# Reordering the first loads of a vision-transformer layer: positions, embedding weights and the first patches on two queues

**Profile.** The page is one execution under the profiler, slowest core; times in us unless marked ns, Lnnn a source line. Parts: engine busy times, 40 slices in busy tenths (PEclk is TensorE's granted clock), DMA queues, the critical chain, the costliest instruction groups (busy, mean ns, idle before and its releaser), DMA issues.

```text
span 93.8 us, 2380 instructions; the slowest of 8 cores (92.6 to 93.8 us)
## 1 busy us (share of the span) xinstructions
PE 86.3 (92%) x872; PEld 47.7 (51%) x872; DVE 61.0 (65%) x203; ACT 45.3 (48%) x107; POOL 51.6 (55%) x71
## 2 busy tenths in 40 slices
PE   5993999999999999999999999999999999999910
PEld 5883998984553233425354555434433333438900
DVE  0149793776968896799408993695347655595690
ACT  0063647796987509257829313323931861420430
POOL 5045625406099997829550330879896789952000
PEclk9999999999999999999999999999999999999999
DMA  1779982000000000000000000000000000200002
GB/s 9 244 99 164 243 360 87 7 3 0 0 7 0 3 3 7 0 0 0 0 0 3 7 0 0 0 7 0 0 0 7 0 0 9 103 0 0 7 11 100
DMA packets 2093, 3.50 MB, mean 37 GB/s; under 512 B 417, under 2 KB 1314, under 8 KB 1954
## 3 DMA queue, kind: packets, MB, share of 16 engines
q1 hardware_dynamic: 1506, 2.87, 11.8%
q10 hardware_dynamic: 576, 0.48, 1.6%
HBM read 2.83 MB, written 0.52 MB: 36 GB/s over the span
## 4 chain that ended last, share of the span: by engine, by line
PE 71%; DVE 12%; DMA 8%; ACT 4%; issue 2%; DVEq 0%; ACTq 0%
PE hid L1279 23%; PE m L1298 14%; DMA xin<-in_patches 8%; PE py L1298 8%; PE m L1087 3%; DVE hg L937 2%; PE m L1249 2%; PE py L1338 2%; PE m L1338 2%; DVE h L838 2%; DVE res L1065 1%; PE m L1096 1%; PE hid L1125 1%; PE m L1238 1%; ACT xn L622 1%
## 5 line engine op out<-in xcount | busy, mean ns | idle before, releaser
L1279 PE MATMUL hid<-xs,w1f 64*64 64x512 f32 x256 | 33.3, 597 | 0.2 <-ACT rl L644 0.2
L479 POOL TENSOR_TENSOR hg<-rl,gt 128x512 f32<-128x512 f32 x21 | 26.5, 1276 | 11.9 <-ACT rl L644 7.9
L937 DVE SCALAR_TENSOR_TENSOR hg<-hid,nb,gt 128x512 f32<-128x512 f32 x35 | 25.3, 746 | 10.0 <-issue 4.4
L1298 PE MATMUL m<-hg,w2f 64*64 64x512 f32 x160 | 26.8, 592 | 0.0
L644 ACT ACTIVATE rl<-hid,per_row_sb 128x512 f32<-128x512 f32 x21 | 14.4, 683 | 16.9 <-PE hid L1279 16.9
L1279 PEld LDWEIGHTS hid<-xs,w1f 64*64 64x64 f32 x256 | 10.3, 133 | 16.7 <-issue 8.8
L1298 PE MATMUL py<-hg,w2f 64*64 64x512 f32 x64 | 16.4, 593 | 0.0
L1298 PEld LDWEIGHTS m<-hg,w2f 64*64 64x64 f32 x160 | 8.1, 133 | 8.3 <-issue 6.7
L527 ACT ACT_TABLE_LOAD x5 | 6.4, 1283 | 5.6 <-issue 5.6
L1087 PE MATMUL m<-ones 128*128 128x128 f32 x48 | 7.7, 322 | 1.0 <-POOL ones L344 1.0
L1298 PEld LDWEIGHTS py<-hg,w2f 64*64 64x64 f32 x64 | 5.7, 133 | 3.9 <-issue 3.4
(11 more groups left out here) (180 smaller groups left out, 127.4 us busy)
## 6 DMA issues: line engine op xcount, KB each, us to landing
w1f<-in_w SPq DMA_DIRECT2D x1, 1024.0 KB, 9.2
w2f<-in_w SPq DMA_DIRECT2D x1, 512.0 KB, 6.6
xin<-in_patches ACTq DMA_DIRECT2D x1, 256.0 KB, 3.4
pos_in_sb<-in_pos SPq DMA_DIRECT2D x1, 256.0 KB, 4.8
xin<-in_patches SPq DMA_DIRECT2D x1, 256.0 KB, 4.4
out<-res SPq DMA_DIRECT2D x1, 256.0 KB, 2.1
out<-res SPq DMA_DIRECT2D x2, 128.0 KB, 1.7
fixed_sb<-in_fixed ACTq DMA_DIRECT2D x1, 128.0 KB, 4.0
```

Source lines behind the costliest of these rows:

```text
L479: nc.gpsimd.tensor_tensor(hg[g % HRING][:, :], relued(g)[:, :], gt[k][n][:, :], ALU.mult).then_inc(gated_pool, 1)
L937: nc.vector.scalar_tensor_tensor(hg[g % HRING][:, :], hid[g % GROUP][:, :], nb1[:, c:c + 1], gt[k][n][:, :], ALU.max, ALU.mult).then_inc(g ...
L1279: last = nc.tensor.matmul(hid[(g + n) % GROUP][its, :], w1f[rows, columns], xs[k][rows, :], start=True, stop=True)
L1298: last = nc.tensor.matmul(y_banks[k][units][n * C:(n + 1) * C, :], w2f[rows, block_of(c)], hg[(g + n) % HRING][rows, :], start=first, stop ...
```

**Old kernel.**

| | before |
|---|---|
| time, median of 3 (lowest, highest) | 97.0 us (95.71, 98.59) |
| the profiled execution, time / span of its slowest core | 95.7 us / 93.8 us |
| busy: TensorE, VectorE, ScalarE, GpSimd | 92%, 65%, 48%, 55% |
| granted TensorE clock, mean by core | 0.987 to 1.000 |
| core 7: first embedding starts, second embedding starts | 4.45 us, 8.64 us |
| core 7: positions plus bias on GpSimd from, first addition on VectorE from | 5.83 us, 6.66 us |

**Task.**

```python
# x: (16, 1, 128, 512) -> 8x8 patches -> (16, 1024, 64)
h = patches @ W.T + b + pos_embed
# linear attention: k, v = per-head layernorm (unbiased deviation) of t = layernorm(h)
kv = einsum('bhnd,bhne->bhde', k, v) / N
h = h + (t @ kv + t)
# 16 experts, 64 -> 128 -> 64, top 2 of 16 gated by softmax
t = layernorm(h)
h = h + layernorm(t + moe(t)) * gamma + beta
```

**Modification.** Before, SyncE's queue held the embedding weights (`tok_w`, 96 KB) and then the positions (256 KB), and ScalarE's queue the first patches (256 KB) in one transfer. Now the positions stand alone in front on SyncE's queue, and ScalarE's holds the embedding weights and then the first patches in two transfers, of columns 0 to 255 and 256 to 511. TensorE waits for each half ahead of its four matmuls. The second patches, and ScalarE's further loads, wait for the second half.

```diff
-        loaded = [sem(f"loaded{k}") for k in range(B)]
+        first_loaded, second_loaded = [sem(f"first_loaded{half}") for half in range(2)], sem("second_loaded")
@@ block.sync
-            sp.dma_start(embed_w[:, EMBED:], tok_w[:, :]).then_inc(wt_in, 16)
             sp.dma_start(pos_in_sb[:, :], pos[:, :]).then_inc(pos_in, 16)
-            sp.wait_ge(loaded[0], 16)
-            sp.dma_start(xin[1][:, :], patches[1, :, :]).then_inc(loaded[1], 16)
+            sp.wait_ge(first_loaded[1], 16)
+            sp.dma_start(xin[1][:, :], patches[1, :, :]).then_inc(second_loaded, 16)
             sp.dma_start(kvaug[C:C + 1, :], kv_bias.unsqueeze(0)).then_inc(k_bias_in, 16)
             sp.wait_ge(pos_in, 16)
             sp.dma_start(w2f[:, :], w2[:, :]).then_inc(w2_in, 16)
@@ block.scalar
-            act.dma_start(xin[0][:, :], patches[0, :, :]).then_inc(loaded[0], 16)
-            act.wait_ge(loaded[0], 16)
+            act.dma_start(embed_w[:, EMBED:], tok_w[:, :]).then_inc(wt_in, 16)
+            for half in range(2):
+                act.dma_start(xin[0][:, half_of(half)], patches[0, :, half_of(half)]).then_inc(first_loaded[half], 16)
+            act.wait_ge(first_loaded[0], 16)
+            act.wait_ge(first_loaded[1], 16)
             act.dma_start(eye, eye_in[:, :]).then_inc(eye_loaded, 16)
@@ block.tensor
             def embed(k):
-                pe.wait_ge(loaded[k], 16)
                 pe.wait_ge(wt_in, 16)
                 pe.wait_ge(wsum_ready, 1)
+                if k == 1:
+                    pe.wait_ge(second_loaded, 16)
                 for half in range(2):
+                    if k == 0:
+                        pe.wait_ge(first_loaded[half], 16)
                     for i in range(HALF_PAIRS):
```

**Effect.** Change in run time: +5.3%.

| | before | after |
|---|---|---|
| time, median of 5 (lowest, highest) | 97.0 us (95.71, 98.59) | 100.89 us (100.39, 101.33) |
| the profiled execution, time / span of its slowest core | 95.7 / 93.8 us | 100.78 / 98.9 us |
| spans of the eight cores | 92.6 to 93.8 us | 95.2 to 98.9 us |
| TensorE busy | 92% | 90% |
| granted TensorE clock, mean by core | 0.987 to 1.000 | 0.979 to 0.996 |

The changed kernel is slower: ratio 1.053, 95% interval 1.046 to 1.060. Medians are of all executions, but a ratio leaves out those that fell into a slower state, which some executions of any kernel do, and so 1.053 is not 100.89 over 97.0. Core 7 is the slowest in both profiles, so it can be compared with itself.

What follows compares the result with a forecast made beforehand. The prediction took the landing of the second patches as the limit: 9.0 to 9.5 us instead of 8.6, with everything behind unchanged, so about +0.6 us gives 97.6 us, range 96.2 to 98.9.

Steps and rivals of the forecast that it cites:

- the path: First 13 us, slowest core: first patches, then second patches, then TensorE without a break; the second patches' landing is the limit.
- a term that was put at nothing: Positions brought forward: work with slack; VectorE's first addition may start about 1 us sooner, worth nothing.
- TensorE in order: Behind the second patches' landing: filler (2.23 us) unchanged, and everything after it is TensorE in order.
- The one term that the prediction did size: Second patches landing at 9.0 to 9.5 us instead of 8.6: +0.4 to +0.9, in sum about +0.6 us.
- the forecast's own addition, 5.2 + 3.8: First patches' second half lands near 5.2 (4.7 to 5.8), then second patches take 3.8 (3.6 to 3.9) us.
- the forecast for about 4.2: Positions, now first on SyncE's queue, land near 4.2 us, as swapping the loads should swap the landings.

**Why the prediction was wrong.**

**The main cause.** The changed kernel is 5.3% slower mainly because the fixed table (128 KB of masks and identities, `fixed_sb`, ScalarE's last early load) lands at 13.2 to 15.8 us instead of 8.5 to 10.7, beside the experts' weights (`w2` and `w1`, 1.5 MB, SyncE's queue) and no longer ahead of them, and TensorE waits for it on seven of the eight cores. On the slowest core that wait is 3.35 us, and the lower clock after it costs another 1.34. With w2 and w1 held until the table had landed, and all else of the change kept, the time was 96.62 us, 1.006 (1.001 to 1.010) of before.

**Where the step failed.** The failed step is the path, and a term that was put at nothing. The prediction took the landing of the second patches for the one limit and said that everything behind it was "TensorE in order". In order is not the same as ready. The first instruction behind the fillers waits for the fixed table, issued third on ScalarE's queue once the first patches are in. Before, that table landed 1.5 us ahead of its use on the slowest core (5.09 + 5.5 = 10.6, used at 12.10), and this margin was never read off the trace. The smallest margin was 0.1 us, on core 3. The change moved the landing on the slowest core by 5.2 us (issue 1.57 later, flight 3.6 longer) and the point where TensorE is ready for it by only 0.4.

**The positions.** The prediction called the positions, brought forward, work with slack that is worth nothing. That was right for VectorE and GpSimd. But the positions were also the gate of w2: SyncE waits for them before it sends 1.5 MB of weights. Landing at 5.7 us, they had held w2 back until 0.63 us after the table on that core, up to 1.05 on others. Landing at 3.8, they held nothing. Taking that wait out of the kernel before, with no other edit, lengthened the table's flight from 3.5 to 5.8 us to 4.9 to 9.4, and the time was 1.019 (1.004 to 1.035) of before.

**Swap or halves.** Either one is enough. With the swap of the queues alone the kernel took 100.06 us, with the first patches in two halves alone 101.65. In the first the positions land early, in the second the table goes out late (the second half lands at up to 6.0 us, the whole landed at 4.2 before); in both the positions no longer hold w2 behind the table.

**What held, and what was luck.** The one term that the prediction did size, +0.6 us for second patches that land later, came out near the mark, but not as it was worked out. On the slowest core the second embedding started at 9.00 us, 0.36 later, for a forecast of 9.0 to 9.5; the forecast's own addition, 5.2 + 3.8, gives 9.0, and the ends of its terms give 8.3 to 9.7. There two misses cancelled: the second half of the first patches landed at 5.75 instead of 5.2, and the second patches took 3.1 us instead of 3.8. With the weights held, the ratio of 1.006 is about +0.5 us, and on the two slowest cores of that run this was not the second patches at all. They landed at 8.0 and 8.2 us, and the second embedding started only at 9.32 and 9.55 because TensorE was late: the embedding weights, moved to the other queue, had landed at 4.5 and 4.8 us instead of 3.9. The prediction gave that move no term. The positions landed near the forecast, at 3.8 us on the slowest core for about 4.2.

**A second path.** On core 2 of the changed kernel TensorE waited 1.97 us for the second patches, the granted clock then fell to 0.50, and the table had landed when it was needed. This core lost 3.1 us by the path that the prediction did name, through the clock, which it did not.

**The clock.** It was left out of the sum. After 3.3 us without a matmul the granted clock was 0.61 for 4.2 us on the slowest core. With nine more filler matmuls in that gap it stayed at 1.00 on a core whose table landed nearly as late, and the time was 99.93 us, 1.040 (1.031 to 1.050) of before; the intervals of the two ratios overlap, so this gain rests on the trace. The Trainium skill, "TensorE: Matmul & The Clock Gate", section "HAM oscillation — how this bites in real kernels", describes waits for a DMA between groups of matmuls that drop the clock so that the next group starts slow. The traces here agree: 0.61 behind the wait for the table, 0.50 behind core 2's wait for the second patches.

**What to carry to other kernels.**

For a change to the order of loads, list for every load up to the first long stretch its issue, landing and first use, and look at the margins, those on the other queue too: here the load that limited next was not in the chain of before. A wait that looks like plain ordering may be what keeps bulk weights off the engines while small tables travel; moving its trigger earlier lets the bulk in. If small loads must land first, gate the bulk on them, not on something that happens to land late; here that gate took the changed kernel from 1.053 to 1.006 of before, although it moved w2 3.3 us back. Filler matmuls in front of a wait help only if the wait is there: on the core where the second patches were late, at 10.9 us, the table had landed at 13.4 and TensorE came to it at 18.10, behind its fillers.

**What the runs showed of the hardware.**

The time of a small transfer depends on what is in the other queue. The 128 KB table landed in 2.9 to 3.9 us with no weights beside it, in 4.2 to 6.9 with the 1.5 MB in rows of 2 KB, and in 6.4 to 9.1 with rows of 4 and 8 KB. The order and the sum of the bytes were the same in the last two, but w1 also went out over 1.9 to 4.3 us instead of 0.4, so how much of the gain is the size of the rows is not shown. In the kernel before, 256 KB of patches and 96 KB of embedding weights, 128 rows each at the head of their queues, landed 0.25 us apart (4.20 and 3.95) on the slowest core: with equal numbers of rows, 2.7 times the bytes made little difference there. The Trainium skill, "DMA: Bandwidth & Descriptors", section "Queues, rings and completion order", says that each DMA engine goes round the queues that have work for it and drains a whole packet of one before it turns to the next. These numbers are compatible with that; no run here shows how large a turn is.

Without a lead over the weights the flight also scattered widely, 3.9 to 9.2 us on the eight cores of the kernel with the halves alone. What sets it within that range was not tried.
